# Nodes, attention table and score table of a four-layer graph network made in one pipeline of seven parts

### What is the reference?

```python
# layer 0
m = h[src] * w
agg = segment_sum(m, dst, 12500)
cnt = segment_sum(ones, dst, 12500)
h_neigh = agg / maximum(cnt, 1.0)[:, None]
y0 = relu(concatenate([h, h_neigh], axis=1) @ W.T + b)
x = layernorm(x + y0)
# layer 1: attention over the edges; Wn needs the x above
Wn = einsum('hfi,ni->nhf', W1, x)              # 12500 x (4 heads x 16)
msg = (Wn[s]*a_s).sum(-1) + (Wn[r]*a_r).sum(-1) + (We_e*a_e).sum(-1)
alpha = softmax of leaky_relu(msg) over each receiver
aggr = segment_sum(alpha * Wn[s], r)
```

### Which lines change?

- The product W·x + b is split in the node's own part and the part of the neighbours' mean. The own part (`xw`) is made in `step_plan`, four windows after each of the first 25 chunks, on PE and ACT, and stored in DRAM; `first_pass` loads it back at its start. The nodes are loaded in `step_plan` too.
- Two windows are turned and multiplied at a time, against block-diagonal weights of 128 rows (`w_own`, `w_mean`, `rhs1`).
- `nodes_0`, `table_1`, `keep_nodes` and `score_table` are one block, `early_nodes`: seven parts of 14 windows in nine steps, in each the mean's product of one part, the layer norm of the one before and the table of the one before that, with three chunks of the edge scores in between. ACT takes the copies out of PSUM that DVE made for table and scores; squares are ACT's too. Tables go to DRAM part by part.
- The score table `ef` lies over the step tables, which `first_pass` has stored in DRAM.

```diff
+class NodeProducts:
+    QUAD, PAIR = 4, 2 * D
...
+    def multiply(self, pe, g):
+        m, n = self.m, self.wins(g) // 2
+        pe.wait_ge(self.s_w, 2)
+        if g >= 1:
+            pe.wait_ge(self.s_xT, g)
+        for i in range(n):
+            j = g * self.QUAD + 2 * i
+            ins = pe.transpose(self.ps[:, i * P:(i + 1) * P], m.x[:, j:j + 2, :].rearrange("p j d -> p (j d)"), m.ident[:])
+        ins.then_inc(self.s_turned, 1)
+        pe.wait_ge(self.s_xT, g + 1)
+        if g >= 1:
+            pe.wait_ge(self.s_made, g)
+        w = n * self.PAIR
+        pe.matmul(self.pm[:, 0:w], self.one[:], self.b4[:, 0:w], start=True, stop=False)
+        for i in range(n):
+            ins = pe.matmul(self.pm[:, i * self.PAIR:(i + 1) * self.PAIR], self.xT[:, i, :], m.w_own[:],
+                            start=False, stop=i == n - 1)
+        ins.then_inc(self.s_mm, 1)
+    def copy(self, act, g):
+        n = self.wins(g) // 2
+        act.wait_ge(self.s_turned, g + 1)
+        if g >= 1:
+            act.wait_ge(self.s_mm, g)
+        act.copy(self.xT[:, 0:n, :], self.ps[:, 0:n * P].rearrange("p (i q) -> p i q", q=P)).then_inc(self.s_xT, 1)
+        act.wait_ge(self.s_mm, g + 1)
+        if g >= 2:
+            act.wait_ge(self.s_put[g % 2], 16 * (g // 2))
+        act.copy(self.out[:, g % 2, 0:n * self.PAIR], self.pm[:, 0:n * self.PAIR]).then_inc(self.s_made, 1)
...
             for g in range(CHUNKS):
                 n, b = size(g), g % 2
                 pe.wait_ge(s_conv, (g + 1) * PER)
...
                     ins = pe.transpose(pb[:, b, 1, 0:n], rows[3][0:n, g % RG], m.ident[0:n, 0:n])
                 ins.then_inc(s_turned, 1)
+                if beside and g < beside.chunks:
+                    beside.multiply(pe, g)
...
                 act.copy(m.tab_f[:, 0:k, g * P:g * P + n], pb[:, b, 0:k, 0:n]).then_inc(s_tabb, 1)
+                if beside and g < beside.chunks:
+                    beside.copy(act, g)
...
+                if beside and g < beside.chunks:
+                    beside.put(sp, g)
+            if beside:
+                beside.done(sp)
...
-def nodes_0(nc, m, x, Wt, b):
...
             for d, t in ((m.src_d, m.tab_u[:, 0]), (m.rel_d, m.tab_u[:, 1]), (m.key_d, m.tab_f[:, 0])):
                 sp.dma_start(d, t).then_inc(s_kept, 16)
+            sp.dma_start(m.xw[:], m.xw_d).then_inc(s_kept, 16)
...
-            link(dve.tensor_copy(m.rhs1[:], pw[0:D, 0:D + 2 * HEADS]))
+            dve.tensor_copy(m.rhs1[0:D, 0:W1COLS], pw[0:D, 0:W1COLS])
+            link(dve.tensor_copy(m.rhs1[D:2 * D, W1COLS:2 * W1COLS], pw[D:2 * D, 0:W1COLS]))
...
-def score_table(nc, m):
+def early_nodes(nc, m):
+    BK = 14
+    BLOCKS, BKP, PAIR = WINS // BK, BK // 2, 2 * D
+    assert BLOCKS * BK == WINS
...
+            def edges(g):
+                if g is None:
+                    return
                 n = size(g)
                 pe.wait_ge(s_rows[g % RG], 16 * (g // RG + 1))
+                if g >= 1:
+                    pe.wait_ge(s_ef, g)
+                for k in range(HEADS):
+                    ins = pe.transpose(pe_[:, k, 0:n], rows[0:n, g % RG, :, k], m.ident[0:n, 0:n])
+                ins.then_inc(s_eturn, 1)
+            for s in range(BLOCKS + 2):
+                b = s - 2
+                if s < BLOCKS:
+                    pe.wait_ge(s_agg, s + 1)
+                    if b >= 1:
+                        pe.wait_ge(s_yT, b)
+                    for i in range(BKP):
+                        ins = pe.transpose(pt[:, i, :], agg[:, 2 * i:2 * i + 2, :].rearrange("p j d -> p (j d)"), m.ident[:])
+                    ins.then_inc(s_t1, 1)
+                edges(chunk(s, 0))
+                if b >= 0:
+                    pe.wait_ge(s_node, (b + 1) * PER)
+                    pe.wait_ge(s_aT, min(s + 1, BLOCKS))
+                    if s >= BLOCKS:
+                        pe.wait_ge(s_yT, b)
+                    for i in range(BKP):
+                        j = b * BK + 2 * i
+                        ins = pe.transpose(pt[:, i, :], m.x[:, j:j + 2, :].rearrange("p j d -> p (j d)"), m.ident[:])
+                    ins.then_inc(s_t2, 1)
+                if s < BLOCKS:
+                    pe.wait_ge(s_aT, s + 1)
+                    if s >= 1:
+                        pe.wait_ge(s_node, (s - 1) * PER + 1)
+                    for i in range(BKP):
+                        ins = pe.matmul(ph[:, i * PAIR:(i + 1) * PAIR], aT[:, i, :], m.w_mean[:], start=True, stop=True)
+                    ins.then_inc(s_m1, 1)
+                edges(chunk(s, 1))
+                if b >= 0:
+                    pe.wait_ge(s_yT, b + 1)
+                    if b >= 1:
+                        pe.wait_ge(s_tab, b)
+                    for i in range(BKP):
+                        ins = pe.matmul(po[:, i // 3, (i % 3) * 2 * W1COLS:(i % 3 + 1) * 2 * W1COLS], yT[:, i, :], m.rhs1[:],
+                                        start=True, stop=True)
+                    ins.then_inc(s_m2, 1)
+                for k in range(2, EACH):
+                    edges(chunk(s, k))
+        @block.scalar
+        def _(act):
+            def edges(g):
+                if g is None:
+                    return
+                n = size(g)
+                act.wait_ge(s_eturn, g + 1)
+                act.copy(m.ef[:, g * P:g * P + n, 0:HEADS].rearrange("p q h -> p h q"), pe_[:, :, 0:n]).then_inc(s_ef, 1)
+            for s in range(BLOCKS + 2):
+                b, d = s - 2, s - 1
+                if s < BLOCKS:
+                    act.wait_ge(s_t1, s + 1)
+                    if s >= 1:
+                        act.wait_ge(s_m1, s)
+                    act.copy(aT[:], pt[:, 0:BKP, :]).then_inc(s_aT, 1)
+                edges(chunk(s, 0))
+                if b >= 0:
+                    act.wait_ge(s_t2, b + 1)
+                    if b >= 1:
+                        act.wait_ge(s_m2, b)
+                    act.copy(yT[:], pt[:, 0:BKP, :]).then_inc(s_yT, 1)
+                if 0 <= d < BLOCKS:
+                    act.wait_ge(s_node, d * PER + HANDS[0])
+                    act.activation(sq[:], m.x[:, windows(d), :], ACT.Square).then_inc(s_hand, 1)
+                edges(chunk(s, 1))
+                if 0 <= d < BLOCKS:
+                    act.wait_ge(s_node, d * PER + HANDS[1])
+                    act.activation(rstd[:], var[:], ACT.Sqrt).then_inc(s_hand, 1)
+                if b >= 0:
+                    act.wait_ge(s_m2, b + 1)
+                    if b >= 2:
+                        act.wait_ge(s_out[b % 2], 16 * (b // 2))
...
+                    act.copy(m.ssr[:, j + 12:j + BK, :], rest[:, :, D:W1COLS]).then_inc(s_tab, 1)
+                for k in range(2, EACH):
+                    edges(chunk(s, k))
         @block.vector
         def _(dve):
+            link = Link(dve, s_inv)
+            link(dve.tensor_scalar(inv[:], m.acc[:, :, D:D + 1].rearrange("p j o -> p (j o)"), 1.0, None, ALU.max))
+            link(dve.reciprocal(inv[:], inv[:]))
+            def mean_of(b):
+                if b >= 1:
+                    dve.wait_ge(s_t1, b)
+                dve.tensor_tensor(agg[:], m.acc[:, windows(b), 0:D], bc(inv[:, windows(b)], 2, D), ALU.mult).then_inc(s_agg, 1)
+            mean_of(0)
+            link = Link(dve, s_node)
+            for b in range(BLOCKS):
+                js = windows(b)
+                x = m.x[:, js, :]
+                link.turn(0, b, PER)
+                if b + 1 < BLOCKS:
+                    mean_of(b + 1)
+                dve.wait_ge(s_m1, b + 1)
+                link(dve.tensor_tensor(h[:], ph[:, 0:BK * D].rearrange("p (j d) -> p j d", d=D), m.xw[:, js, :], ALU.add))
+                link(dve.scalar_tensor_tensor(out=x, in0=h[:], scalar=0.0, in1=x, op0=ALU.max, op1=ALU.add))
+                link(dve.reduce_sum(mean[:], x, AX.X))
+                link(dve.tensor_scalar(mean[:], mean[:], 1.0 / D, None, ALU.mult))
+                link(dve.tensor_tensor(x, x, bc(mean[:], 2, D), ALU.subtract))
+                assert link.n == HANDS[0]
+                dve.wait_ge(s_hand, 2 * b + 1)
+                link(dve.reduce_sum(var[:], sq[:], AX.X))
+                link(dve.tensor_scalar(var[:], var[:], 1.0 / D, LN_EPS, ALU.mult, ALU.add))
+                assert link.n == HANDS[1]
+                dve.wait_ge(s_hand, 2 * b + 2)
+                link(dve.reciprocal(rstd[:], rstd[:]))
+                link(dve.tensor_tensor(x, x, bc(rstd[:], 2, D), ALU.mult))
+                assert link.n == PER
+            dve.wait_ge(s_tab, BLOCKS)
+            link = Link(dve, s_split)
+            link(dve.tensor_copy(rcv[:], m.ssr[:, :, HEADS:]))
+            split(dve, link, rcv[:], m.srb[:], HEADS)
         @block.sync
         def _(sp):
+            for b in range(BLOCKS):
+                sp.wait_ge(s_node, (b + 1) * PER)
+                sp.dma_start(m.x_d[:, windows(b), :], m.x[:, windows(b), :]).then_inc(s_kept, 16)
+                sp.wait_ge(s_tab, b + 1)
```

(217 more changed lines are left out.)

8 lines of the change are left out of this document (3 added, 5 removed).

### What did one profiled run look like?

How to read it: one execution, slowest core, us unless ns; L and a number is a source line. 1 busy time by engine, 2 the same in 40 slices (tenths; PEclk the granted TensorE clock), 3 DMA queues, 4 the chain that set the end, 5 groups by cost and what they waited for, 6 DMA issues and landing times. The chain is left out here.

```text
span 17739.7 us, 243798 instructions
## 1 busy us (share of the span) xinstructions
PE 8262.1 (47%) x37230; PEld 7307.6 (41%) x37231; DVE 9192.3 (52%) x26728; ACT 4616.2 (26%) x18625; POOL 12572.1 (71%) x13216
## 2 busy tenths in 40 slices
PE   3444433333555555555573333333333444444443
PEld 3444433333455555555433333333332444444443
DVE  4333333333477777777647777633334444444444
ACT  1222222221122222222222111100002444444443
POOL 7777777773477777777537777777773777777775
PEclk9999999999999999999999999999998555555555
DMA  2111111111333333333331111211112222222222
GB/s 59 42 42 42 40 27 26 26 26 21 87 85 85 85 85 85 85 85 85 99 113 27 26 26 30 44 26 26 26 26 39 53 54 53 53 53 54 53 53 46
DMA packets 718643, 930.85 MB, mean 52 GB/s; under 512 B 303438, under 2 KB 329164, under 8 KB 716422
## 3 DMA queue, kind: packets, MB, share of 16 engines
q0 software_dynamic: 423856, 454.56, 14.8%
q1 hardware_dynamic: 294618, 474.69, 8.8%
HBM read 719.41 MB, written 202.59 MB: 52 GB/s over the span
## 5 line engine op out<-in xcount | busy, mean ns | idle before, releaser
L838 POOL DMA_INDIRECT l_rows<-t_d,l_idx_st x3232 | 3108.6, 962 | 1182.5 <-issue 970.0
L1173 POOL DMA_INDIRECT gat_rows<-t_d,gat_idx_st x3232 | 3064.4, 948 | 1006.3 <-issue 965.2
L614 POOL DMA_INDIRECT l_rows<-in_x,l_idx_st x3232 | 3062.7, 948 | 994.6 <-issue 972.1
L1768 POOL DMA_INDIRECT p_rows<-x_d,p_idx_st x3232 | 3061.4, 947 | 993.2 <-issue 965.5
L850 PE MATMUL l_ps<-l_rows,l_oh 128*128 128x64 f32 x6464 | 1483.1, 424 | 2647.6 <-DMA l_rows<-t_d,l_idx_st 1309.3
L626 PE MATMUL l_ps<-l_msg,l_oh 128*128 128x65 f32 x6464 | 1482.2, 421 | 2311.7 <-DVE acc L341 1675.0
L850 PEld LDWEIGHTS l_ps<-l_rows,l_oh 128*128 128x128 f32 x6464 | 1409.2, 331 | 2723.0 <-issue 2574.0
L626 PEld LDWEIGHTS l_ps<-l_msg,l_oh 128*128 128x128 f32 x6464 | 1409.1, 331 | 2394.7 <-DVE acc L341 2181.6
L341 DVE TENSOR_TENSOR acc<-acc,l_ps 128x65 f32 x3232 | 725.2, 224 | 2602.5 <-DVE acc L341 1790.7
L1277 PE MATMUL gat_ps<-gat_msg,gat_oh 128*128 128x72 f32 x6464 | 1488.6, 425 | 1059.4 <-DVE gat_msg L1337 1059.4
L1277 PEld LDWEIGHTS gat_ps<-gat_msg,gat_oh 128*128 128x128 f32 x6464 | 1409.2, 331 | 1176.1 <-DVE gat_tot L1357 1143.0
(11 more groups left out here) (304 smaller groups left out, 11705.9 us busy)
## 6 DMA issues: line engine op xcount, KB each, us to landing
cur_d<-gat_cur SPq DMA_DIRECT2D x404, 288.0 KB
gat_keyrow<-keyb_d SPq DMA_DIRECT2D x404, 256.0 KB
p_keyrow<-keyb_d SPq DMA_DIRECT2D x404, 256.0 KB, 3.4
l_rows<-in_x,l_idx_st POOLq DMA_INDIRECT x3232, 2.4
gat_rows<-t_d,gat_idx_st POOLq DMA_INDIRECT x3232
l_rows<-t_d,l_idx_st POOLq DMA_INDIRECT x3232, 2.4
p_rows<-x_d,p_idx_st POOLq DMA_INDIRECT x3232
t_d<-mi_tab SPq DMA_DIRECT2D x98, 512.0 KB, 2.6
```

The source lines that it names most:

```text
L614: pool.indirect_dma_start(rows[:, r, s, :], None, table, bass.IndirectOffsetOnAxis(idx_st[:, r, s:s + 1], 0)).then_inc(s_rows[r], 16)
L838: pool.indirect_dma_start(rows[:, r, s, :], None, table, bass.IndirectOffsetOnAxis(idx_st[:, r, s:s + 1], 0)).then_inc(s_rows[r], 16)
L1173: pool.indirect_dma_start(rows[:, r, s, :], None, m.t1_d, bass.IndirectOffsetOnAxis(idx_st[:, r, s:s + 1], 0)).then_inc(s_rows[r], 16)
L1768: pool.indirect_dma_start(rows[:, r, s, :], None, m.x3_d, bass.IndirectOffsetOnAxis(idx_st[:, r, s:s + 1], 0)).then_inc(s_rows[r], 16)
```

### How fast was the old version?

| what | value |
|---|---|
| time, median of 3 runs | 17741.72 us (17738.79 to 17743.86) |
| span of the profiled execution | 17739.7 us |
| PE busy | 8262.1 us (47%) |
| DVE busy | 9192.3 us (52%) |
| ACT busy | 4616.2 us (26%) |
| POOL busy | 12572.1 us (71%) |

### What happened to the run time?

Change in run time: -1.6%.

| | before | after |
|---|---|---|
| time, median of 4 runs | 17740.76 us (17738.79 to 17743.86) | 17442.12 us (17437.82 to 17475.34) |
| ratio | | 0.9835, 95% interval 0.9823 to 0.9847 |
| span of the profiled execution | 17739.7 us | 17473.2 us |
| the joint: first DVE instruction behind the first pass to the first memset of the attention pass | 388.7 us | 91.4 us |
| last gather of the first pass to the first gather of the attention pass | 422.0 us | 125.3 us |

The kernel became 298.6 us faster; 17511 us with 17480 as the lower bound was forecast. The profiled execution of after is the slowest of its four runs (17475.34 us; the others are at 17437.82 to 17443.84): the joint gained 297.3 us in it (296.7 between the gathers of the two passes), and its four gather passes together were 29 us longer than before, at 949 to 951 ns for a gather in three of them where before had 947 to 948.

A forecast was written before the change was run, and what follows sets the result against it. PE's order of work, 99 us, was taken to bound the pipeline; with hand-offs, fill and ends the joint was 145 us instead of 389. 17741.7 - 244 + 13 = 17511 us, 8 times in 10 between 17480 and 17560.

The forecast's parts named there:

- the charges for added work: Own product in the schedule, 8 us, and loading it back at the first pass's start, 5 us: 13 us added.
- All of the joint is on the path: Between first and attention pass: all 388.7 us count, since each block waits for all engines of the one before.
- The pipeline is bound by TensorE's order of work: New joint: matmuls 45 us, turns 25 us, scores 29 us on PE; 99 us in place of about 170.
- 2 to 4 us of hand-offs a step: Nine steps of the new joint: added for hand-offs staying in line (edge copy, root, scale, next mean).
- 8 us to fill: Start of the new joint: some 8 us to fill the pipeline.
- 10 us at the end: End of the new joint: 10 us for the last stores, the split and the block's ends.
- The load leaves the joint: The 20 us load of the nodes no longer stands in the joint.
- Cost of the own product in the schedule: Schedule's 26 chunks: some 3 us a chunk mostly fits PE's 109.6 us of waiting for DVE; 8 us charged.
- Loading it back, 5 us: First pass's start: 5 us charged for loading the own product back.
- The rival, the own product stretching the schedule by 10 us a chunk: Schedule: 25 chunks each over 10 us longer, joint held near 389 us, about 17990 us; slower given 0.02.

### Why was the prediction right in direction and wrong in size?

The main cause of the measured gain is the joint, the stretch between the first pass and the attention pass, which went from 388.7 to 91.4 us; 297.3 us there account for the 298.6 us of the kernel. Two of its terms are waits read from the trace of the kernel before, the others come from runs with one thing changed:

| | us |
|---|---|
| nodes and table, even with their parts one after the other: 289.5 to 144.6 | 144.9 |
| wait for the two stores and the first score gather | 36.0 |
| wait for the nodes' load | 19.6 |
| scores on their own, turned through one PSUM buffer where there were two, and copied by ACT: 43.5 to 56.0 | -12.5 |
| the parts overlapped: 200.7 to 143.1 | 57.6 |
| the scores laid into the pipeline's gaps: 143.1 to 91.4 | 51.7 |

The forecast was 17511 us, not below 17480. Of the 68.9 us by which the kernel was faster than that, 53.6 us are the joint's (145 us forecast) and 12 to 13 us the charges for added work, which hardly came.

- **All of the joint is on the path: right.** With the parts put one after the other the joint was 200.7 us and the kernel 17552.69 us; the joint's 109.3 us show as 110.6 us of time.
- **The pipeline is bound by TensorE's order of work, 99 us, with 2 to 4 us of hand-offs a step, 8 us to fill and 10 us at the end, 145 us in all: wrong.** This is the step that failed, in the work's size and in the path. The price of a turn (0.25 us) and of a product (0.46 us) was taken from a stage in which TensorE idles after every group. In the pipeline the same work took 67.3 us, 0.26 us for a product of the means and 0.31 us for one of the table, and the step of 10.1 us is set by DVE's chain: 40.7 of 50.5 us busy, the rest mostly waits for ACT's squares and none for TensorE, and with the scores taken out of TensorE's order a step fell by 0.3 us at most. At the measured 67.3 us the forecast's sum would still be 113 us, 22 us too long, because the hand-offs of TensorE run beside DVE's chain. At the old prices a full step would hold 14 turns, 14 products and three chunks of the scores, 3.5 + 6.5 + 3.3 = 13.3 us of TensorE (an estimate from the old rows), and the forecast's 14 us a step would have been near. By place, the larger part of the miss lies at the two ends: the first two and the last two of the nine steps, with what stands ahead of them and behind, took 41 us where the forecast has 18 us and four steps of 14, 74 us together; the five full steps took 50.4 us where it has 70.
- **Why a product got cheaper: TensorE's clock, not its shape.** With the parts one after the other, seven table products took 3.73 us, behind 8.9 us of idling and seven turns, with the clock granted at 0.50; with every instruction doubled, so that the engine hardly idles, fourteen took 3.60 us at 1.00. The old kernel's own products, unchanged, fell in two of fourteen groups from 3.25 to 1.78 us when turns that nothing reads were put behind them. What raises the clock was not found: the same kernel had 59 us in which TensorE was busy for 49.93 us at 0.53.
- **Overlap inside the joint is a little over a third.** The forecast argued from idle engines; 144.9 us came off the nodes and the table with their parts one after the other. Half as many turns and products are 31.3 us of it: with each of them issued twice TensorE was busy for 32.2 us more and the joint 31.3 us longer. Doubled so, they are as many as the old kernel had and cost 94.3 us of TensorE in place of 139.1, in part at the higher clock: 44.8 us, an estimate that takes this busy time as time on the path too. The remaining 69 us are put down to fewer DVE passes, copies and hand-offs; that is argued, no run took these apart.
- **The load leaves the joint: right**, 19.6 us. The two stores and the gather behind them, 36.0 us, were seen as idling and not priced on their own.
- **Cost of the own product in the schedule, 8 us: right in kind, mis-sized.** It measured 0.8 us at most, since TensorE's 109.6 us of waiting there took 75.7 us of work. **Loading it back, 5 us: nothing measurable.** The first pass from its first gather to its last took 4046.3 us before, 4056.3 us in the profiled execution of after, whose gathers were all dearer, and 4046.8 us in the kernel with the parts apart, which loads it just the same.
- **The rival, the own product stretching the schedule by 10 us a chunk, did not come**; the margin was TensorE's wait for DVE in the schedule, of which 26.7 us remain.

### What carries over to other kernels?

Price the matmuls of a new pipeline at both levels of the clock, not only by the stage that is replaced: here that stage showed 0.46 us a product and the pipeline 0.26. Then ask which engine's chain sets a step; what the others do beside it is not added. Before counting on overlap, count what each serial block waits for and how many instructions it needs for a window; here that, with the load and the own product laid beside the schedule, gave 188 of 297 us, and work that is small beside its neighbour (the scores, 0.3 us a step at most) can then be laid into the gaps. The limit of this pipeline is now DVE's chain: TensorE idles for 11.5 of the 50.5 us, 2.3 us a step.

### What did the runs show of the hardware that was not expected?

The granted clock's mean fell from 0.904 to 0.644 while the kernel became faster. The page of before shows the first line here, that of after the second:

```profile
PEclk9999999999999999999999999999998555555555
```

```profile
PEclk9999999999555555555555555555555555655555
```

In the attention pass the clock reads 1.00 before and 0.50 after, and the matmuls of that pass take 425 ns each in both. From 5000 to 6000 us, before and after:

```profile
5000.00:6000.00 1000.00, 596.84 (x2900) 530.87 (x2900) 743.42 (x1700) 293.40 (x1199) 756.49 (x799) 1.00 0.36 85
L1277 PE MATMUL gat_ps<-gat_msg,gat_oh 128*128 128x72 f32 x1600 | 368.4, 425 | 262.7 <-DVE gat_msg L1337 262.7
5000.00:6000.00 1000.00, 593.42 (x2885) 527.95 (x2884) 742.33 (x1697) 293.94 (x1200) 756.67 (x798) 0.50 0.38 85
L1407 PE MATMUL gat_ps<-gat_msg,gat_oh 128*128 128x72 f32 x1589 | 366.1, 425 | 262.7 <-DVE gat_msg L1467 262.7
```

In the first pass, too, where 1.00 is shown, 16 passes take 3.67 us:

```profile
3705.09 3.67 PE L626 MATMUL l_ps<-l_msg,l_oh 128*128 128x65 f32 x16 [6.34 <-DVE acc L341]
```

That is 0.23 us each, the price that goes with 0.50 elsewhere, where 0.12 to 0.13 us goes with 1.00 (in the doubled pipeline, behind 4 us that its trace records at 0.50). So the 1.00 that stands in a trace ahead of its first recorded change can't be read as 2.4 GHz, and the mean over a kernel says little; the durations tell the level. The Trainium skill, "TensorE: Matmul & The Clock Gate", section "What's actually happening", says that "the default state is throttled, and activity releases the throttle". The 3.73 us for 14 passes behind idling and 3.60 us for 28 without it agree; the 59 us of the old kernel with added turns, busy for 49.93 us at 0.53, show that being busy did not always release it. Its section "Seeing it yourself" warns that the clock's trace events can't be fully trusted. The equal 425 ns at two recorded clocks agree.

The number of columns entered the price of a float32 pass little: 0.232 us for 64 columns in the old product (3.25 us for 14, also where that kernel with added turns showed a clock of 0.50), 0.266 us for 144 at the same level. And the profiled execution of after had gathers dearer by 2 to 3 ns, which came to 29 us over the four passes; why is open.
